# Products of the mixer scan on GpSimd, small operands in PSUM, and a state-space scan weighed in pairs

**Profile.** The page is one execution under the profiler, slowest core; times in us unless marked ns, Lnnn a source line. Parts: engine busy times, 40 slices in busy tenths (PEclk is TensorE's granted clock), DMA queues, the critical chain, the costliest instruction groups (busy, mean ns, idle before and its releaser), DMA issues. The chain is left out here.

```text
span 7119.4 us, 185418 instructions
## 1 busy us (share of the span) xinstructions
PE 5978.5 (84%) x76196; PEld 4340.6 (61%) x76196; DVE 5767.6 (81%) x10537; ACT 3443.9 (48%) x7490; POOL 3106.5 (44%) x1651
## 2 busy tenths in 40 slices
PE   5456555589997979999999999999788879999999
PEld 4455455467776765555555555555466658888888
DVE  8899999655554869999999999999766658778886
ACT  4333333233332457777877778777555521221221
POOL 1000000011110109999999999999722213223222
PEclk8677777799998989999999999999899989999999
DMA  3221111210101341112111111211111110000000
GB/s 95 64 49 41 42 47 36 66 36 32 42 26 41 125 141 35 47 33 59 36 51 41 42 44 36 65 38 35 42 56 53 37 71 8 9 8 8 9 8 6
DMA packets 385857, 312.96 MB, mean 44 GB/s; under 512 B 169444, under 2 KB 354791, under 8 KB 384647
## 3 DMA queue, kind: packets, MB, share of 16 engines
q1 hardware_dynamic: 382566, 300.75, 14.4%
q10 hardware_dynamic: 2464, 0.26, 0.0%
HBM read 193.93 MB, written 106.95 MB: 42 GB/s over the span
## 5 line engine op out<-in xcount | busy, mean ns | idle before, releaser
L2096 POOL TENSOR_TENSOR ss_ch<-ss_h,ss_c_all 128x1024 f32<-128x1024 f32 x1024 | 2401.1, 2399 | 163.2 <-DVE ss_h L2119 124.1
L2119 DVE TENSOR_TENSOR_SCAN ss_h<-ss_decay,banks 128x1024 f32<-128x1024 f32 x1024 | 2260.0, 2268 | 173.2 <-PE banks L2016 167.8
L2016 PE MATMUL banks<-ss_diag,ss_dxT 128*32 128x256 f32 x32768 | 1988.8, 383 | 86.1 <-ACT ss_diag L2066 73.0
L2016 PEld LDWEIGHTS banks<-ss_diag,ss_dxT 128*32 128x32 f32 x32768 | 1004.8, 110 | 897.6 <-DVE ss_h L2119 259.8
L2075 ACT ACTIVATE ss_decay<-ss_dt,ss_neg_a 128x510 f32<-128x510 f32 x2048 | 1359.6, 711 | 303.3 <-DVE ss_h L2119 297.1
L627 PE MATMUL banks<-ms_rprod,ident 128*128 128x128 f32 x2048 | 466.8, 400 | 509.7 <-DVE ms_rprod L713 509.7
L2066 ACT ACTIVATE ss_diag<-ident,ss_bT 128x128 f32<-128x128 f32 x2048 | 694.9, 387 | 224.6 <-PE banks L2016 215.2
L627 PEld LDWEIGHTS banks<-ms_rprod,ident 128*128 128x128 f32 x2048 | 431.2, 260 | 540.1 <-DVE ms_rprod L713 475.7
L2406 POOL TENSOR_TENSOR pk_blockhot<-pk_onehot,pk_parts 128x2048 bf16<-128x2048 bf16 x96 | 345.4, 3626 | 935.8 <-DVE pk_parts L2647 935.8
L2023 PE MATMUL banks<-ss_ch,ss_stacked 128*32 128x256 f32 x8192 | 641.0, 383 | 80.1 <-POOL ss_ch L2096 80.1
L651 ACT ACTIVATE ms_square<-ms_S 128x256 f32<-128x256 f32 x512 | 213.5, 417 | 712.7 <-DVE ms_S L762 704.5
(11 more groups left out here) (314 smaller groups left out, 9815.1 us busy)
## 6 DMA issues: line engine op xcount, KB each, us to landing
ss_c_all<-keep_cn SPq DMA_DIRECT2D x512, 64.0 KB, 2.1
ss_dt<-keep_dt SPq DMA_DIRECT2D x256, 128.0 KB, 3.7
keep_v<-ms_cx_values SPq DMA_DIRECT2D x32, 512.0 KB, 2.8
l_va<-keep_v SPq DMA_DIRECT2D x32, 512.0 KB, 4.2
l_kf<-keep_k SPq DMA_DIRECT2D x32, 256.0 KB, 3.5
keep_x<-l_x SPq DMA_DIRECT2D x32, 256.0 KB, 2.1
keep_xc<-si_xc SPq DMA_DIRECT2D x16, 512.0 KB, 3.8
keep_zs<-si_zs SPq DMA_DIRECT2D x16, 512.0 KB, 4.8
```

The source lines that it names most:

```text
L2016: m = T_.matmul(inp[u % 2][s * CB:(s + 1) * CB, g, :, t * P:(t + 1) * P], inputs[i % 2][0][:, g, t, u * CB:(u + 1) * CB], diag[slot][:, g, ...
L2096: G_.tensor_tensor(whole(ch[u % CHS]), whole(h[u % 4]), whole(c_all[slot]), ALU.mult).then_inc(weighed, 1)
L2119: V.tensor_tensor_scan(whole(h[u % 4]), whole(decay[u % 4]), whole(inp[u % 2]), 0.0, ALU.mult, ALU.add).then_inc(scanned, 1)
```

**Timings so far.**

| what | before |
|---|---|
| median time | 7115.69 us |
| profiled execution | 7121.2 us |
| span of its trace | 7119.4 us |
| mixer scan, 245 to 1335 us | 1090.0 us long; DVE busy 1054.25, ACT 353.36, POOL 0.00, PE 616.01 |
| state-space scan, 2662 to 5112 us | 2450.0 us long; POOL busy 2398.43, PE 2317.25, DVE 2296.89, ACT 1921.69 |
| granted TensorE clock in the two | 0.72 and 0.99 of full speed |

**Computes.**

```python
def step(state, rkv):                                   # mixer scan, layer 0
    r_t, k_t, v_t = rkv
    pred = jnp.einsum('bhij,bhj->bhi', state, k_t)
    err = pred - v_t
    state = dec * state - et * (err[..., :, None] * k_t[..., None, :])
    n = jnp.maximum(jnp.sqrt(jnp.sum(state * state, axis=(-2, -1), keepdims=True)), 1e-08)
    state = state * jnp.where(n > max_norm, max_norm / n, 1.0)
    wkv = jnp.einsum('bhij,bhj->bhi', state, r_t)
    return (state, wkv)
```

```python
def step(h, inp):                                       # state-space scan, layer 1
    dt_t, Bx_t, Cx_t, x_t = inp
    dA = jnp.exp(dt_t[..., None] * A)
    h = dA * h + (dt_t * x_t)[..., None] * Bx_t[:, None, :]
    y = jnp.einsum('bdn,bn->bd', h, Cx_t) + D_param * x_t
    return (h, y)
```

**Change tried.** In the mixer scan the product of the state with r moves from VectorE to GpSimd, which starts it when VectorE's product with k of the next step is done; VectorE waits for the product of two steps back ahead of its update. VectorE reduces directly behind its k product and handles the root after that. The small tiles raw, pred, inv, root and a copy of dec lie in PSUM (banks 7 and 4) instead of SBUF, and the context projection that runs beside it uses bank 0 instead of 4.
In the state-space scan the hardware loop is replaced by all blocks written out, so that block numbers are constants. GpSimd multiplies two jobs with one instruction of 128x2048, and the scan results are held as four pairs, the weighed tiles as four pairs. TensorE takes up a sum of four jobs one step later than before.

```diff
-    raw, pred, err = sb("raw", [P, 2 * D]), sb("pred", [P, 2 * D]), sb("err", [P, 2, D])
+    err = sb("err", [P, 2, D])
+    raw, pred, dec_held = bank[7][:, 128:128 + 2 * D], bank[7][:, 192:192 + 2 * D], bank[7][:, 256:258]
-    n2, root, inv, fdec = sb("n2", [P, 2]), sb("root", [P, 2]), sb("inv", [P, 2]), sb("fdec", [P, 2])
+    n2, fdec = sb("n2", [P, 2]), sb("fdec", [P, 2])
+    root, inv = bank[4][:, 0:2], bank[7][:, 320:322]
...
-    def r_product(V, t):
-
-        n = t - 1
-        if n >= 2 * GR and n % GR == 0:
-            V.wait_ge(*summed_r.at(n // GR - 2))
-        m = V.tensor_tensor(rprod[:, n // GR % 2, n % GR, :, :].rearrange("p (e i) j -> p e i j", e=2), S_[:, t % 2, :, :, :],
-                            rep(R_[:, n, :, :], 2, D), ALU.mult)
-        if n % GR == GR - 1:
-            m.then_inc(multiplied_r.sem, 1)
+    def gpsimd(G):
+
+        for n in range(T):
+            if n % CH == 0:
+                G.wait_ge(*steps[n // CH % 2].at(n // CH // 2))
+            if n >= 2 * GR and n % GR == 0:
+                G.wait_ge(*summed_r.at(n // GR - 2))
+            if n < T - 1:
+                G.wait_ge(*multiplied.at(n + 1))
+            else:
+                G.wait_ge(*state.at(n))
+            G.tensor_tensor(rprod[:, n // GR % 2, n % GR, :, :].rearrange("p (e i) j -> p e i j", e=2), S_[:, (n + 1) % 2, :, :, :],
+                            rep(R_[:, n, :, :], 2, D), ALU.mult).then_inc(multiplied_r.sem, 1)
...
-        V.tensor_tensor(prod[:, :, :, :], now, rep(K_[:, t, :, :], 2, D), ALU.mult).then_inc(*own.up())
-        multiplied = own.now()
+        V.tensor_tensor(prod[:, :, :, :], now, rep(K_[:, t, :, :], 2, D), ALU.mult).then_inc(multiplied.sem, 1)
+        V.wait_ge(*multiplied.at(t))
+        V.tensor_reduce(raw, prod[:, :, :, :].rearrange("p e i j -> p (e i) j"), AX.X, ALU.add).then_inc(*own.up())
         if t:
-            r_product(V, t)
             V.wait_ge(*rooted.at(t - 1))
-            V.tensor_scalar(inv[:, :], root[:, :], 1.0 / max_norm, 1.0, ALU.mult, ALU.max).then_inc(*own.up())
-        inverted = own.now()
-        V.wait_ge(*multiplied)
-        V.tensor_reduce(raw[:, :], prod[:, :, :, :].rearrange("p e i j -> p (e i) j"), AX.X, ALU.add).then_inc(*own.up())
-        if t:
-            V.wait_ge(*inverted)
-            V.reciprocal(FF[:, t, :], inv[:, :]).then_inc(*own.up())
+            V.tensor_scalar(inv, root, 1.0 / max_norm, 1.0, ALU.mult, ALU.max).then_inc(*own.up())
+            V.wait_ge(*own.now())
+            V.reciprocal(FF[:, t, :], inv).then_inc(*own.up())
...
+        if t > 1:
+            V.wait_ge(*multiplied_r.at(t - 2))
         for e in range(2):
             V.scalar_tensor_tensor(flat(after[:, e, :, :]), flat(now[:, e, :, :]), fdec[:, e:e + 1], flat(outer[:, e, :, :]),
                                    ALU.mult, ALU.subtract).then_inc((state if e else half).sem, 1)
...
-    h = [sb(f"h{n}", [P, G, NQ, T]) for n in range(4)]
-    ch = [sb(f"ch{n}", [P, G, NQ, T]) for n in range(CHS)]
+    h = [sb(f"h{n}", [P, 2, G, NQ, T]) for n in range(4)]
+    ch = [sb(f"ch{n}", [P, 2, G, NQ, T]) for n in range(4)]
...
-    def blocks_of(engine, step):
-
+    def blocks_of(step):
 
         for i in range(GROUPS):
-            for u in range(UN):
-                step(i, 0, u, 0)
-            with engine.Fori(0, BLOCKS // 2 - 1) as pair:
+            for k in range(BLOCKS):
                 for u in range(UN):
-                    step(i, pair * 2 + 1, u, 1)
-                for u in range(UN):
-                    step(i, pair * 2 + 2, u, 0)
-            for u in range(UN):
-                step(i, BLOCKS - 1, u, 1)
+                    step(i, k, u, k % 2)
...
-            part, v = ((w - 2, v - 1) if w > 1 else (w + 2, v - 2))
+            part, v = ((0, v - 1) if w == 3 else (w + 1, v - 2))
...
-            G_.wait_ge(scanned, m + 1)
-            if u % FOUR == 0:
+            G_.wait_ge(scanned, number(i, k, u) + 1)
+            if u % FOUR == 1:
                 after(G_, summed, four(i, k, u // FOUR) - 1)
-            G_.tensor_tensor(whole(ch[u % CHS]), whole(h[u % 4]), whole(c_all[slot]), ALU.mult).then_inc(weighed, 1)
-
-        blocks_of(G_, step)
+            G_.tensor_tensor(ch[u // 2 % 4][:, :, :, :, :].rearrange("p j g n t -> p j (g n t)"),
+                             h[u // 2 % 4][:, :, :, :, :].rearrange("p j g n t -> p j (g n t)"), rep(whole(c_all[slot]), 1, 2), ALU.mult
+                             ).then_inc(weighed, 1)
+
+        blocks_of(step)
...
-            after(V, weighed, m - 3)
-            V.tensor_tensor_scan(whole(h[u % 4]), whole(decay[u % 4]), whole(inp[u % 2]), 0.0, ALU.mult, ALU.add).then_inc(scanned, 1)
+            if u % 2 == 0:
+                after(V, weighed, pair(i, k, u // 2) - 3)
+            V.tensor_tensor_scan(whole(h[u // 2 % 4][:, u % 2, :, :, :]), whole(decay[u % 4]), whole(inp[u % 2]), 0.0, ALU.mult, ALU.add).then_inc(scanned, 1)
```

More of the change, by code:

```diff
@@ L523, in tensor @@
                     lhsT, rhs = lhsT + [self.ones[:, :]], rhs + [self.bias[:, n - 1, :]]
-                m = project(T_, self.chip.bank[1 + n], lhsT, rhs, col=t * C)
+                m = project(T_, self.chip.bank[(1, 2, 3, 0)[n]], lhsT, rhs, col=t * C)
             m.then_inc(self.projected.sem, 1)
@@ L535, in scalar @@
         for n in range(4):
-            layer, src = n // 2, self.chip.bank[1 + n][:, :]
+            layer, src = n // 2, self.chip.bank[(1, 2, 3, 0)[n]][:, :]
             A.wait_ge(*self.projected.at(b, n + 1))
@@ L574, in mixer_scan @@
     half, state, rooted = st.mark("first_head_ready"), st.mark("state"), st.mark("rooted")
-    squared, multiplied_r, summed_r, cut = st.mark("squared", 2), st.mark("r_multiplied"), st.mark("r_summed"), st.mark("r_cut")
+    squared, multiplied, multiplied_r, summed_r, cut = st.mark("squared", 2), st.mark("multiplied"), st.mark("r_multiplied"), st.mark("r_summed"), st.mark("r_cut")
     measured, spread_root, spread_ready = st.mark("measured"), st.mark("spread_root"), st.mark("spread_ready")
@@ L620, in tensor @@
                 q = t // GR - 1
-                T_.wait_ge(*multiplied_r.at(q))
+                T_.wait_ge(*multiplied_r.at((q + 1) * GR - 1))
                 if q * GR % CH == 0 and q * GR // CH > 1:
@@ L653, in scalar @@
                 A.wait_ge(*squared.at(t, e + 1))
-            A.activation(root[:, :], n2[:, :], ACT.Sqrt).then_inc(rooted.sem, 1)
+            A.activation(root, n2[:, :], ACT.Sqrt).then_inc(rooted.sem, 1)
             next(work, None)
@@ L668, in vector @@
         V.wait_ge(*own.now())
+        V.tensor_copy(dec_held, dec[:, :]).then_inc(*own.up())
         V.tensor_tensor(et32[:, :, :], one32[:, :, :], rep(et[:, :], 2, D), ALU.mult).then_inc(*own.up())
@@ L678, in vector @@
             step(V, t)
-        V.wait_ge(*state.at(T - 1))
-        r_product(V, T)
         V.wait_ge(*rooted.at(T - 1))
-        V.tensor_scalar(inv[:, :], root[:, :], 1.0 / max_norm, 1.0, ALU.mult, ALU.max).then_inc(*own.up())
+        V.tensor_scalar(inv, root, 1.0 / max_norm, 1.0, ALU.mult, ALU.max).then_inc(*own.up())
         V.wait_ge(*own.now())
-        V.reciprocal(FF[:, T, :], inv[:, :]).then_inc(*own.up())
+        V.reciprocal(FF[:, T, :], inv).then_inc(*own.up())
         V.wait_ge(*own.now())
@@ L733, in step @@
             V.wait_ge(*state.at(t - 1))
-        V.tensor_tensor(prod[:, :, :, :], now, rep(K_[:, t, :, :], 2, D), ALU.mult).then_inc(*own.up())
-        multiplied = own.now()
+        V.tensor_tensor(prod[:, :, :, :], now, rep(K_[:, t, :, :], 2, D), ALU.mult).then_inc(multiplied.sem, 1)
+        V.wait_ge(*multiplied.at(t))
+        V.tensor_reduce(raw, prod[:, :, :, :].rearrange("p e i j -> p (e i) j"), AX.X, ALU.add).then_inc(*own.up())
         if t:
-            r_product(V, t)
             V.wait_ge(*rooted.at(t - 1))
-            V.tensor_scalar(inv[:, :], root[:, :], 1.0 / max_norm, 1.0, ALU.mult, ALU.max).then_inc(*own.up())
-        inverted = own.now()
-        V.wait_ge(*multiplied)
-        V.tensor_reduce(raw[:, :], prod[:, :, :, :].rearrange("p e i j -> p (e i) j"), AX.X, ALU.add).then_inc(*own.up())
-        if t:
-            V.wait_ge(*inverted)
-            V.reciprocal(FF[:, t, :], inv[:, :]).then_inc(*own.up())
+            V.tensor_scalar(inv, root, 1.0 / max_norm, 1.0, ALU.mult, ALU.max).then_inc(*own.up())
+            V.wait_ge(*own.now())
+            V.reciprocal(FF[:, t, :], inv).then_inc(*own.up())
         V.wait_ge(*own.now())
-        V.tensor_tensor(by_e(pred[:, :]), by_e(raw[:, :]), rep(FF[:, t, :], 2, D), ALU.mult).then_inc(*own.up())
+        V.tensor_tensor(by_e(pred), by_e(raw), rep(FF[:, t, :], 2, D), ALU.mult).then_inc(*own.up())
         predicted = own.now()
-        V.tensor_tensor(fdec[:, :], FF[:, t, :], dec[:, :], ALU.mult).then_inc(*own.up())
+        V.tensor_tensor(fdec[:, :], FF[:, t, :], dec_held, ALU.mult).then_inc(*own.up())
         V.wait_ge(*predicted)
```

(82 more changed lines are left out.)

**Outcome.** The edit saved 2.5% of the run time.

The changed kernel takes 6941.2 us as the median of four runs (6937.22 to 6948.65) against 7117.2 us for the kernel before, measured beside it. The ratio is 0.9754, with a 95% interval from 0.9737 to 0.9771: 176 us are gone.

The account below looks back on a forecast made before the run. VectorE was taken to pace the mixer scan and GpSimd the state-space scan. The sum was 7116 - 85 (mixer) - 60 (state-space scan), about 6970 us, with a range of 6890 to 7050 us.

Parts of the forecast that it names:

- Mixer: about 0.36 us a step, of which 85 us were kept as the sum: Mixer scan: r product leaves VectorE, pred starts near 1.71 us instead of 2.07; 92 us over 256 steps, 85 kept.
- GpSimd's product, begun right after the k product, would be done before the outer product: Mixer step: GpSimd's product lasts about 1159 ns, ends near 1.95 us, ahead of the outer product at 2.16; wait always met.
- Operands in PSUM: a few microseconds of cost: Mixer scan: a little taken off the 92 us gain for operands in PSUM, leaving 85 us.
- The counter-case of the prediction: Mixer: GpSimd's product takes 2.2 us, holding VectorE's outer product and update; 0.8 us a step lost, about 7230 us; slower 0.06.
- State-space scan: 60 us: State-space scan, paced by GpSimd: 60 us taken as gain, with PE's 2317 us limiting it to about 130 us.
- The pairs: State-space scan: one start-up instead of two saves 60 to 150 ns for each of 512 pairs, 30 to 75 us.
- The loop ends cost little: State-space scan: loop ends cost little, since GpSimd idles only some 50 us inside the window.

**Why the prediction was right in direction and close in size.**

The forecast was 6970 us, a gain of 145, and the kernel took 6941.2 us, a gain of 176. The main cause of the measured outcome is that both scans were held by one engine's instruction stream, and both streams were made shorter: VectorE's step in the mixer scan from 4.16 to 3.83 us (82.6 us over the scan) and in the state-space scan GpSimd's time per job from 2.345 to 2.274 us, while the loop's stops went (94.5 us).

**Mixer: about 0.36 us a step, of which 85 us were kept as the sum.** Right: 0.33 us a step and 82.6 us. The r product had held 0.61 us of VectorE's issue, and just over half of it came back, because the reduction now waits for the k product itself (0.73 us from start to start) and the root's two instructions stand one behind the other after it: the product of the reduced sums with the norm factor began at 1.73 us of the step, where 1.71 was forecast, instead of 2.07. Moving the r product and moving the root's instructions were not run apart.

**GpSimd's product, begun right after the k product, would be done before the outer product.** Right, with less room than thought. It began at 0.77 us of the step, took 1269 ns, not 1159, and ended 0.15 us ahead of the outer product in the median of the 256 steps, where 0.2 us were forecast. (The forecast's own 0.75 + 1.16 makes 1.91 and not 1.95.)

**Operands in PSUM: a few microseconds of cost.** This step was misjudged, though the sum didn't suffer. The tiles in PSUM are what makes the move pay. With raw, pred, inv, root and dec in SBUF and nothing else altered the kernel took 7085.4 us: the two-element scaling of the root was held until GpSimd's product ended (749 ns instead of 158; it had been 160 ns on SBUF tiles before the change, with GpSimd idle), and a step took 4.39 us, longer than the 4.16 us without GpSimd. Leaving the small tiles in SBUF would have cost 144 us, against the 83 us that the whole move won. The counter-case of the prediction had the mechanism, VectorE held behind GpSimd, but looked for it at the large instructions with two SBUF tiles, which here come after GpSimd is done. No run had GpSimd's product reach into those.

**State-space scan: 60 us.** Too small; it gave 94.5. One of its two terms was off.
- The pairs were put at 30 to 75 us, from an estimate of 60 to 150 ns saved for a pair. That was sound: with single jobs and everything written out the scan took 2414.1 us against 2351.0 with pairs, so the pairs, with the ring of tiles and the later sum that belong to them, were worth 63 us. The mean durations have 174 ns a pair (2 x 2399 - 4624), and the time from one product to the next fell by 142 ns a pair. The page GPSIMD Engine Reference of the Trainium skill, section 3.1, has 4497 ns for a tensor_tensor add of 2048 fp32 elements; the 4624 ns of the product here lie 3% above it.
- "The loop ends cost little" was the step that failed. Written out with single jobs the scan took 31.4 us less than before. The 16 jumps back stopped TensorE for 42 us together, and the granted clock was 0.5 (1.2 GHz) for 31 us at nine of them; GpSimd, the pacing engine, was idle for 31 us more than without the loop. I had seen an idle time of 50 us in the window and counted none of it as winnable.

**The two terms don't simply add.** Pairs with the loop kept brought 27.5 us (2418.0 us), written-out single jobs 31.4 us, both together 94.5 us. So the loop cost 67 us beside pairs and 31 beside single jobs. TensorE's own time divides both: its matmuls, the same number, took 36 us longer with the loop beside pairs and 18 us longer beside single jobs, as the granted clock was at 0.5 for 75 and 31 us at the stops and nowhere without the loop; the rest, 31 and 14 us, is more idle time of TensorE. At a GpSimd pace of 2.345 us a job TensorE had time to catch up after a stop; at 2.274 us it hardly has, since its own busy time is 2296 us for 1024 jobs, 2.24 us each. That TensorE's slack is the reason fits these numbers but was not isolated. The stops themselves grew from 42 to 58 us. TensorE went on 1.6 to 1.8 us after the end of a 16 KB packet on an instruction queue in 30 of the 32, and with pairs that packet began 0.4 to 0.9 us after the start of the stop, before the change mostly 0.3 to 0.4 us ahead of it. Why it came later, and what held the two stops of over 6 us, stays open.

**What to carry to other kernels.**

When work moves from VectorE to GpSimd, list each VectorE instruction that runs beside it, the tiny ones too, and ask what it reads and writes in SBUF: here five tiles of at most 32 elements a partition decided between a gain of 83 us and a loss of 63, and the one instruction seen to be held has two elements. Start the GpSimd product where VectorE has single-input or PSUM work, and see that it ends before the next instruction with two SBUF tiles; that last point was kept here and not put to the test. In a pipeline over four engines look for short idle times of the pacing engine that come back at the same place of a loop: they can be the jump of a neighbour. Count with a jump what follows it too: here TensorE's clock was at half for a while after most stops, and the loop cost 67 us instead of 31 once GpSimd's pace had come close to TensorE's own.

**What the runs showed of the hardware that was not expected.**

- A VectorE tensor_scalar of two elements a partition, SBUF to SBUF, lasted 749 ns on average beside a GpSimd product of 1269 ns, 158 ns with its tiles in PSUM beside the same product, and 160 ns on SBUF tiles with GpSimd idle.
- Of two products started 0.04 us apart the later one, GpSimd's, bore the delay (1767 instead of 1268 ns in the median) and VectorE's did not (691 ns).
- A jump back of the hardware loop stopped TensorE for 2.3 to 3.2 us with single jobs and 3.1 to 6.3 us with pairs, with about 1300 matmuls in the body. In 30 of these 32 stops TensorE went on 1.6 to 1.8 us after the end of a 16 KB packet on an instruction queue.
- At 14 of the 16 stops with pairs, each of 3.1 us or more, the granted clock fell to 0.5 (1.2 GHz), 75 us together, and 32 matmuls took 3.63 us instead of 1.93. Without the loop it stayed at 1.00 through the scan.
- GpSimd's fp32 product costs 1269 ns for 512 elements, 2399 for 1024 and 4624 for 2048: one instruction of double length is 139 and 174 ns shorter than two.
